# Twelve expert streams, each with one tile fewer

**Profiler page.** The page is one execution under the profiler, slowest core; times in us unless marked ns, Lnnn a source line. Parts: engine busy times, 40 slices in busy tenths (PEclk is TensorE's granted clock), DMA queues, the critical chain, the costliest instruction groups (busy, mean ns, idle before and its releaser), DMA issues. The chain is left out here.

```text
span 2162.0 us, 43161 instructions
## 1 busy us (share of the span) xinstructions
PE 1589.7 (74%) x12105; PEld 1464.6 (68%) x12129; DVE 1276.8 (59%) x5212; ACT 1169.9 (54%) x3524; POOL 1118.7 (52%) x1044
## 2 busy tenths in 40 slices
PE   4667877799749968889488696997599777870650
PEld 3556777688648857778487685897499676770650
DVE  5888664775635445757666566457466688551321
ACT  3545556566636655556365564675467575650430
POOL 2155342365565135663766766533662477646326
PEclk8778889899869988999699898999799898895785
DMA  6112211232233253332334523323332543443422
GB/s 195 49 40 89 79 59 54 75 118 84 84 98 89 73 168 97 104 95 77 93 96 133 160 88 102 114 87 92 94 115 85 152 127 97 138 131 95 127 84 83
DMA packets 257114, 217.37 MB, mean 101 GB/s; under 512 B 38633, under 2 KB 210290, under 8 KB 256882
## 3 DMA queue, kind: packets, MB, share of 16 engines
q1 hardware_dynamic: 216690, 134.86, 21.0%
q0 software_dynamic: 28672, 58.78, 9.0%
q10 hardware_dynamic: 11520, 20.98, 2.6%
HBM read 120.64 MB, written 93.85 MB: 99 GB/s over the span
## 5 line engine op out<-in xcount | busy, mean ns | idle before, releaser
L902 ACT ACTIVATE sb_x_hT<-hid,sb_wall 128x128 f32<-128x128 f32 x1872 | 543.7, 377 | 468.2 <-PE hid L856 464.4
L469 POOL DMA_INDIRECT routed_rows<-sb_send,sb_slot x448 | 468.0, 1045 | 406.6 <-DVE sb_slot L458 268.2
L486 POOL DMA_INDIRECT sb_yin<-expert_rows,sb_slot_y x448 | 448.8, 1002 | 334.1 <-DMA expert_rows<-sb_x_y 200.3
L868 PE MATMUL xy<-sb_wall,sb_x_hT 128*128 x3744 | 535.2, 284 | 56.1 <-ACT sb_x_hT L902 36.5
L856 PE MATMUL hid<-sb_x_xT,sb_x_w 128*128 128x128 f32 x3744 | 538.2, 286 | 38.5 <-DVE sb_x_w L928 28.2
L868 PEld LDWEIGHTS xy<-sb_wall,sb_x_hT 128*128 128x128 f32 x3744 | 474.7, 196 | 77.9 <-issue 76.2
L856 PEld LDWEIGHTS hid<-sb_x_xT,sb_x_w 128*128 128x128 f32 x3744 | 487.8, 201 | 49.2 <-ACT sb_x_xT L895 31.5
L928 DVE COPY sb_x_w<-sb_wall 128x512 f32 (+1 forms) x544 | 225.0, 418 | 443.0 <-PE hid L856 400.6
L846 PE MATMUL xy<-sb_const,sb_x_row 128*128 128x128 f32 x544 | 92.1, 297 | 149.8 <-DMA sb_x_row<-routed_rows 149.7
L935 DVE TENSOR_TENSOR sb_x_y<-xy,sb_b 128x128 f32<-128x128 f32 x544 | 120.6, 283 | 98.6 <-PE xy L868 97.5
L895 ACT ACTIVATE sb_x_xT<-xy 128x512 f32<-128x512 f32 x136 | 83.7, 615 | 171.8 <-PE xy L846 96.4
(11 more groups left out here) (246 smaller groups left out, 2561.2 us busy)
## 6 DMA issues: line engine op xcount, KB each, us to landing
sb_x_row<-routed_rows SPq DMA_DIRECT2D x544, 64.0 KB
expert_rows<-sb_x_y SPq DMA_DIRECT2D x136, 256.0 KB, 2.4
sb_adj<-adj SPq DMA_DIRECT2D x64, 256.0 KB, 3.5
residual<-sb_xw ACTq DMA_DIRECT2D x64, 256.0 KB, 2.0
sb_xin<-residual SPq DMA_DIRECT2D x64, 256.0 KB, 3.6
sb_wall<-F_w SPq DMA_DIRECT2D x48, 256.0 KB
routed_rows<-sb_pad SPq DMA_DIRECT2D x120, 64.0 KB, 1.7
routed_rows<-sb_send,sb_slot POOLq DMA_INDIRECT x448
```

Of the source, the lines that this page charges most:

```text
L469: g.indirect_dma_start(R.xbuf[T.side], bass.IndirectOffsetOnAxis(ap=R.slot[:, c, n:n + 1], axis=0), R.send[u][:, j, :], None).then_inc(S[f ...
L486: g.indirect_dma_start(y[:, j, c, :], None, R.ybuf[k % 2][T.side][0:TILES[k][T.side] * P, :], bass.IndirectOffsetOnAxis(ap=R.slot_y[:, c, ...
L868: last = pe.matmul(y, X.hT[n % 2][:, c * P:(c + 1) * P], R.wall[:, bass.ds(e * Y.WB + (Y.H + c * P), P)], start=(c == 0), stop=(c == Y.NC ...
L902: last = a.activation(X.hT[n % 2][:, cs], X.hid[n % 2][:, cs], func, bias=R.wall[:, bass.ds(e * Y.WB + (Y.WC + c), 1)])
```

**Old kernel.**

| what | before |
| --- | --- |
| time, median of 3 runs | 2160.78 us |
| time of the profiled execution | 2163.8 us |
| its span in the trace | 2162.0 us |
| TensorE matmul busy | 1589.7 us (74%) |
| VectorE busy | 1276.8 us (59%) |
| ScalarE busy | 1169.9 us (54%) |
| GpSimd busy | 1118.7 us (52%) |
| tiles in the four layers | 544 |
| mean granted TensorE clock | 0.869 |

**Computes.**

```python
x = x + _L0_gnn_ref(_layernorm(x, axis=-1), adj, ...)
x = x + _L0_ffn_ref(_layernorm(x, axis=-1), ...)    # and so for layers 1, 2 and 3
# the expert part of layer 0 (2 experts a token; layer 1 takes 1, layers 2 and 3 take 2)
gate_logits = xf @ Wg + bg
top_w, top_i = jax.lax.top_k(gate_logits, TOP_K)
for e in range(E):                                  # E = 8
    h = jax.nn.gelu(xf @ W1[e] + b1[e], approximate=False)   # 512 wide, in layer 3 256
    out = out + w_dense[:, e:e + 1] * (h @ W2[e] + b2[e])
```

**Modification.** A stream gets as many tiles as its routes can need at most: routed rows divided by 128, plus 7 for the experts' partly filled tiles. Before, this number was rounded up to a multiple of 8. Streams with two experts a token go from 40, 56, 56 tiles to 39, 55, 55, those of layer 1 from 24, 32, 32 to 23, 31, 31: from 544 tiles to 532. The last quad of each stream has three tiles. Numbering still goes by multiples of 8, so the last tile raises the tile semaphores by 2. The lists of sides become lists per layer with the same values, and the plan's table keeps its rounded length.

```diff
-TILES = [[-(-(n * k // P + E - 1) // IDS) * IDS for n in SIDE_TOKENS] for k in TOPK]
-TMAX = max(max(t) for t in TILES)
+TILES = [[n * k // P + E - 1 for n in tokens] for k, tokens in zip(TOPK, SIDE_TOKENS)]
+TMAX = -(-max(max(t) for t in TILES) // IDS) * IDS
...
-        self.tiles, self.quads = range(t0, t0 + self.n), range(self.q0, self.q0 + self.n // QUAD)
+        self.tiles, self.quads = range(t0, t0 + self.n), range(self.q0, self.q0 + -(-self.n // QUAD))
+        self.t1 = t0 + -(-self.n // IDS) * IDS
...
+    def of(self, q):
+        return range(min(QUAD, self.t0 + self.n - QUAD * q))
+
+    def up(self, n):
+        return self.t1 - n if n == self.tiles[-1] else 1
...
-            for i in range(QUAD):
+            for i in self.of[q]:
                 last = pe.transpose(X.xy[(q + 1) % 2][:, i * P:(i + 1) * P], X.row[q % 4][:, i, :], R.ident)
...
-            last.then_inc(S["h_ps"], 1)
+            last.then_inc(S["h_ps"], Y.up(n))
...
-            if n % QUAD == QUAD - 1:
+            if n % QUAD == QUAD - 1 or n == Y.tiles[-1]:
                 last.then_inc(S["y_ps"], 1)
...
-            a.activation(X.xT[q % 2], X.xy[(q + 1) % 2], ACT.Copy).then_inc(S["rT"], 1)
+            n = len(self.of[q]) * P
+            a.activation(X.xT[q % 2][:, 0:n], X.xy[(q + 1) % 2][:, 0:n], ACT.Copy).then_inc(S["rT"], 1)
...
-            v.tensor_copy(X.w[n % 3][:, 0:Y.H], R.wall[:, bass.ds(e * Y.WB, Y.H)]).then_inc(S["w"], 1)
+            v.tensor_copy(X.w[n % 3][:, 0:Y.H], R.wall[:, bass.ds(e * Y.WB, Y.H)]).then_inc(S["w"], Y.up(n))
...
-            s.dma_start(to.rearrange("(i p) d -> p i d", p=P), X.y[q % 2]).then_inc(S[f"yst{q % 4}"], 16)
+            at, n = (q - Y.q0) * QUAD, len(self.of[q])
+            to = R.ybuf[Y.k % 2][Y.side][at * P:(at + n) * P, :]
+            s.dma_start(to.rearrange("(i p) d -> p i d", p=P), X.y[q % 2][:, 0:n, :]).then_inc(S[f"yst{q % 4}"], 16)
```

More of the change, by code:

```diff
@@ L44 @@
 TOPK = [2, 1, 2, 2]
[L46 to L51, removed]
+SIDE = [[0, 0, 1, 1, 1, 2, 2, 2]] * 4
+SIDES = [max(side) + 1 for side in SIDE]
+STREAM = np.cumsum([0] + SIDES).tolist()
+FIRST = [[side.index(s) for s in range(max(side) + 1)] for side in SIDE]
+LAST = [[HALVES - 1 - side[::-1].index(s) for s in range(max(side) + 1)] for side in SIDE]
+SIDE_TOKENS = [[side.count(s) * HG * P for s in range(max(side) + 1)] for side in SIDE]
+RS = max(max(t) for t in SIDE_TOKENS) + P
 XROWS = E * RS + E * P
-TILES = [[-(-(n * k // P + E - 1) // IDS) * IDS for n in SIDE_TOKENS] for k in TOPK]
-TMAX = max(max(t) for t in TILES)
-JN = max(SIDE_TOKENS) // P
-LAYER_TILES = [sum(t) for t in TILES]
+TILES = [[n * k // P + E - 1 for n in tokens] for k, tokens in zip(TOPK, SIDE_TOKENS)]
+TMAX = -(-max(max(t) for t in TILES) // IDS) * IDS
+JN = max(max(t) for t in SIDE_TOKENS) // P
 C_ID, C_TRI, C_EBASE, C_PRIO, C_J, C_LE, C_T = np.cumsum([0, P, P, E, E, JN, E * E]).tolist()
@@ L113, in __init__ @@
         self.loaded = 16 * (self.it + 1)
-        self.side = SIDE[self.n]
+        self.side = SIDE[min(self.k, LAYERS - 1)][self.n]
         self.old = h >= 2
@@ L316, in route_rank_pe @@
                          rows(chosen[:, j, :], HG - 1 - j), start=False, stop=(j == HG - 2))
-    if T.n in LAST:
+    if T.n in LAST[T.k]:
         pe.matmul(so_far(T, R), R.ones_b, before, start=True, stop=False)
@@ L476, in gather_pool @@
     k = T.k - 1
-    R.tiles.stored(g, S, k, T.side)
-    g.wait_ge(S["placed"], k * SIDES + T.side + 1)
+    side = SIDE[k][T.n]
+    R.tiles.stored(g, S, k, side)
+    g.wait_ge(S["placed"], STREAM[k] + side + 1)
     for u in T.us:
@@ L485, in gather_pool @@
                 n = T.n * HG + (u - T.us[0]) * GB + j
-                g.indirect_dma_start(y[:, j, c, :], None, R.ybuf[k % 2][T.side][0:TILES[k][T.side] * P, :],
+                g.indirect_dma_start(y[:, j, c, :], None, R.ybuf[k % 2][side][0:TILES[k][side] * P, :],
                                      bass.IndirectOffsetOnAxis(ap=R.slot_y[:, c, n:n + 1], axis=0)).then_inc(S[f"y{u}"], 16)
@@ L686, in plan_dve @@
 def plan_dve(v, S, R, T):
-    k, side, n_tiles = T.k, T.side, TILES[T.k][T.side]
+    k, side = T.k, T.side
+    n_tiles = -(-TILES[k][side] // IDS) * IDS
     chain = R.chains[k]
@@ L700, in plan_dve @@
     if k:
-        R.tiles.stored(v, S, k - 1, side)
+        R.tiles.stored(v, S, k - 1, min(side, SIDES[k - 1] - 1))
     chain.wait(R.total_at[side])
     n8, t8, end8, to_y = R.plan_n, R.plan_t, R.plan_end, R.plan_y
-    if side + 1 < SIDES:
+    if side + 1 < SIDES[k]:
         R.base_at[side + 1] = chain.done(v.tensor_tensor(R.ebase[side + 1], R.ebase[0], R.total[side], ALU.subtract))
@@ L736, in plan_dve @@
     yield T.h + 2.92
-    n0, n1 = FIRST[side] * HG, (LAST[side] + 1) * HG
+    n0, n1 = FIRST[k][side] * HG, (LAST[k][side] + 1) * HG
     chain.wait(to_y_at)
@@ L758, in plan_sync @@
     yield T.h + 2.9
-    no = T.k * SIDES + T.side + 1
+    no = STREAM[T.k] + T.side + 1
     s.wait_ge(S["pad_table"], no)
@@ L773, in __init__ @@
     def __init__(self, k, side, t0):
-        self.k, self.side, self.no = k, side, k * SIDES + side + 1
+        self.k, self.side, self.no = k, side, STREAM[k] + side + 1
         self.n = TILES[k][side]
         self.t0, self.q0 = t0, t0 // QUAD
-        self.tiles, self.quads = range(t0, t0 + self.n), range(self.q0, self.q0 + self.n // QUAD)
+        self.tiles, self.quads = range(t0, t0 + self.n), range(self.q0, self.q0 + -(-self.n // QUAD))
+        self.t1 = t0 + -(-self.n // IDS) * IDS
         self.qn = self.quads[-1] + 1
@@ L794, in __init__ @@
     def __init__(self, R):
-        self.R, self.streams, t0 = R, [], 0
-        self.nth, seen = {}, [0] * QUAD
+        self.R, self.streams, self.of, t0 = R, [], {}, 0
+        self.nth, self.nst, seen, stored = {}, {}, [0] * QUAD, [0] * QUAD
         for k in range(LAYERS):
-            for side in range(SIDES):
+            for side in range(SIDES[k]):
                 X = Stream(k, side, t0)
                 self.streams.append(X)
-                t0 += X.n
+                t0 = X.t1
                 for q in X.quads:
-                    seen[q % 4] += 16 * QUAD
-                    self.nth[q] = seen[q % 4]
+                    seen[q % 4] += 16 * len(X.of(q))
+                    stored[q % 4] += 16
+                    self.nth[q], self.nst[q] = seen[q % 4], stored[q % 4]
+                    self.of[q] = X.of(q)
     def stream(self, k, side):
-        return self.streams[k * SIDES + side]
+        return self.streams[STREAM[k] + side]
     def rows_landed(self, eng, S, q):
@@ L812, in y_stored @@
     def y_stored(self, eng, S, q):
-        eng.wait_ge(S[f"yst{q % 4}"], self.nth[q] // QUAD)
+        eng.wait_ge(S[f"yst{q % 4}"], self.nst[q])
     def stored(self, eng, S, k, side):
@@ L903, in hidden @@
                                     bias=R.wall[:, bass.ds(e * Y.WB + (Y.WC + c), 1)])
-            last.then_inc(S["h"], 1)
+            last.then_inc(S["h"], Y.up(n))
         for Y in self.streams:
@@ L969, in store @@
             s.wait_ge(S["y"], q + 1)
-            to = R.ybuf[Y.k % 2][Y.side][(q - Y.q0) * QUAD * P:(q - Y.q0 + 1) * QUAD * P, :]
-            s.dma_start(to.rearrange("(i p) d -> p i d", p=P), X.y[q % 2]).then_inc(S[f"yst{q % 4}"], 16)
+            at, n = (q - Y.q0) * QUAD, len(self.of[q])
+            to = R.ybuf[Y.k % 2][Y.side][at * P:(at + n) * P, :]
+            s.dma_start(to.rearrange("(i p) d -> p i d", p=P), X.y[q % 2][:, 0:n, :]).then_inc(S[f"yst{q % 4}"], 16)
         for Y in self.streams:
@@ L975, in run_sync @@
             s.wait_ge(S["table"], Y.no)
-            last = HALVES * Y.k + LAST[Y.side]
+            last = HALVES * Y.k + LAST[Y.k][Y.side]
             s.wait_ge(S["padded"], 16 * E * Y.no)
@@ L1603, in load_experts @@
         if k:
-            s.wait_ge(S["y"], R.tiles.stream(k - 1, SIDES - 1).qn)
+            s.wait_ge(S["y"], R.tiles.stream(k - 1, SIDES[k - 1] - 1).qn)
         H = HID[k]
@@ L1630, in sync @@
         s.wait_ge(S["pad"], 1)
-        for side in range(SIDES):
+        for side in range(max(SIDES)):
             for e in range(E):
@@ L1788, in build @@
         R.ident = R.const[:, C_ID:C_ID + P]
-        R.ebase = [R.const[:, C_EBASE:C_EBASE + E]] + [sb(f"base{side}", [P, E])[:, :] for side in range(1, SIDES)]
-        R.total = [sb(f"total{side}", [P, E])[:, :] for side in range(SIDES)]
+        R.ebase = [R.const[:, C_EBASE:C_EBASE + E]] + [sb(f"base{side}", [P, E])[:, :] for side in range(1, max(SIDES))]
+        R.total = [sb(f"total{side}", [P, E])[:, :] for side in range(max(SIDES))]
         R.prio = R.const[:, C_PRIO:C_PRIO + E]
@@ L1827, in sides @@
         def sides(name, n, dt=F32):
-            return [sb(f"{name}{side}", [1, n], dt)[:, :] for side in range(SIDES)]
+            return [sb(f"{name}{side}", [1, n], dt)[:, :] for side in range(max(SIDES))]
         R.tab_e, R.tab_r, R.tab_pad = sides("tab_e", TMAX, I32), sides("tab_r", TMAX, I32), sides("tab_pad", E, I32)
@@ L1848, in build @@
```

(6 more changed lines are left out.)

**After the run.** The kernel needs nearly the same time, 0.45% more.

The changed kernel takes 2173.86 us, the median of 11 runs (2164.85 to 2177.65), beside 2162.97 us (2159.13 to 2166.67) for the kernel before in the same runs: a ratio of 1.0045, with a 95% interval of 1.0031 to 1.0059. It is slower, by some 10 us, although twelve tiles of work are gone.

What follows compares the result with a forecast made beforehand. TensorE was taken to set the pace while a stream runs. Twelve tiles were worth 9 x 1.9 + 3 x 1.3 = 21 us, two thirds of it showing: 14 us, to 2147 us, range 2135 to 2159 us.

Steps and rivals of the forecast that it cites:

- adds no instruction: In all twelve streams: the change removes the last tile, which works on idle rows, and adds no instruction; full worth 21 us.
- the strongest way to a slower kernel: Tiles spread anew over the same window swap with mixer steps, some 2 us each per layer: about 2168 us; slower 0.09.
- the ends of the streams on the path: At stream ends GpSimd waits for last stores before gathering, 200.3 us in 8 waits; in three layers weight copies wait too.
- 1.9 us of TensorE for a tile: While a stream runs, a tile of 512 hidden columns costs 1.9 us of TensorE; in layer 3, 1.2 to 1.5 us.
- two thirds (14 us): Share of the 21 us expected to show, as TensorE waits a fifth of the time and some stream ends aren't waited for.
- the tail: After the other work only the last stream and its gathers remain, so that stream's tile, 1.2 to 1.5 us, counts in full.

**Why the prediction was wrong.**

The forecast was a gain of 14 us, and the change costs some 10. The main cause: the change moves the tiles in the engines' static order, and the order costs more than the missing tiles give. `due` divides a stream's window by its number of tiles, so with one tile fewer every tile but the first comes later against the mixers' steps. With this new spacing alone, and all 544 tiles kept, the kernel took 2199.84 us beside 2166.3 for the kernel before, 33.5 us more. With the tiles away alone, and the old spacing, it took 2138.78 us, 27.5 us less.

- The step that failed. The forecast's sum has no term for the new spacing: it took "adds no instruction" to mean "adds no time". The text did name the spacing as the strongest way to a slower kernel, as a few exchanges of some 2 us each, with a time of 2168 us. That is 21 us above the forecast of 2147, and slower got a chance of 0.09. In fact the spacing reaches all twelve streams, and costs 33.5 us.
- Where the gain was to show. The forecast had the ends of the streams on the path, where GpSimd waits for the last stores before it gathers. That was right: with the tiles away and the old spacing these eight waits fell from 200.3 to 185.3 us, about a tile's time each. In the changed kernel they add up to 203.7 us: the last tile left stands nearly where the removed one stood, and in layer 1's last stream the wait is 14.25 us in place of 2.19.
- How much of the gain shows. The estimate was 1.9 us of TensorE for a tile in layers 0 to 2 and 1.3 us in layer 3, 21 us in all, of which two thirds (14 us) were to show, because TensorE is idle for a fifth of the time and some stream ends aren't waited for. Eight of the twelve ends are waited for, and the waits there fell by 15.0 us. The first stream of layer 0, whose end isn't, gave nothing: from its plan to its end it takes 239.0 us with and without the last tile. Yet with the old spacing the missing tiles gave 27.5 us (21 to 35 by the interval), more than the 14 and no less than the 21. Where the rest comes from isn't shown: the two profiled executions differ by only 18.6 us. In the changed kernel the tail gave about 1 us for its tile, where 1.2 to 1.5 were put down.
- What an exchange does. In these traces VectorE does its steps in order and doesn't pass over one that waits. In layer 1's last stream of the changed kernel a weight copy waits 3.61 us and a result 4.09 us for TensorE, amid the steps that choose the experts for the next layer; these steps take 12.7 us where the kernel with the tiles away and the old spacing needs 3.6. TensorE meanwhile waits for mixer steps and falls to the lower of its two clocks: between the same two steps of VectorE 43.8 us go by in place of 32.8, at a granted clock of 0.84 in place of 1.00. With the new spacing in this one stream alone the kernel took 2154.11 us, 15 us more than with old spacing throughout. The Trainium skill, PSUM — Partial Sum Buffer, section "Engine vs sequencer instructions", calls the queues of ScalarE, VectorE and GpSimd strict FIFO; the 3.61 and 4.09 us in front of ready steps agree with it.
- It isn't a loss everywhere. In the first stream of layer 0 the new spacing is the better one: there alone, it brought the kernel to 2127.63 us, 11 us less than old spacing throughout and 1.7% less than the kernel before.

The rival that the shorter streams themselves cost something (less TensorE work and so a lower clock, three-tile quads) falls: the kernel with exactly these streams and the old spacing is the faster one, with 563 us of idle TensorE against 591 in the changed kernel and the same busy time.

Two streams were tried one by one. By the ratios of the runs the new order costs 1.8% without the last tiles, some 38 us; the two streams alone make up 6 of these (16 lost, 10 gained). The other 32 lie in the other ten streams or in several acting together. They were only read by setting steps of the two traces side by side: GpSimd's steps lose some 13 us between 420 and 676 us, behind the first stream, and 10 more up to 1151 us. Why the first stream gains was followed no further than its stretch: 225.6 in place of 239.0 us, at a granted clock of 0.89 in place of 0.86.

**What to carry to other kernels.**

Where several programs are woven into one static order by a count (a window divided by the number of tiles), a change of that count is two changes: the work, and the place of every step. Change them one at a time: here the work alone gave 1.3%, and a divisor in one line turned that into a loss of 0.45%. When such a count changes, keep the old spacing first, and then try the new one stream by stream.

**What was unexpected in the hardware.**

TensorE's mean granted clock doesn't carry the price of an order. One profiled execution of the kernel with the new spacing and all tiles seems to say so: 26.1 us more TensorE busy time than the kernel before for the same 12105 instructions, at 0.860 against 0.869. But its executions at 0.870 and 0.871 took 2196.48 and 2192.09 us, and the kernel before at 0.870 took 2161.89 and 2163.96 us.

In single places the clock does fall with the waits. In layer 1's last stream of the changed kernel TensorE had waited 3.04 us for VectorE and 1.00 us for ScalarE; the granted clock from 1158.93 to 1165.76 us was 0.50, the lower level, and tile steps that take 0.89 us elsewhere stood 1.71 to 1.84 us apart.
